# Two decoder layers on one core: the last feed-forward part for six of eight batches moved into the second cross-attention's last batch, and another way into that cross-attention

### What does this kernel compute?

```python
x = x + _L0_attn_ref(_layernorm(x), ...)
x = x + _L0_xattn_ref(_layernorm(x), ctx_768, ...)      # first cross-attention, 16 heads of 8
x = x + _L0_ffn_ref(_layernorm(x), ...)
x = x + _L1_attn_ref(_layernorm(x), ...)                # four gated recurrent layers
x = x + _L1_xattn_ref(_layernorm(x), ctx_768, ...)      # second cross-attention
x = x + _L1_ffn_ref(_layernorm(x), ...)                 # last feed-forward part

def _L1_xattn_ref(x, context, g_x, b_x, g_c, b_c, Wq, Wk, Wv, Wo):   # 16 heads of 64
    xn = layer_norm(x, g_x, b_x)                        # x: (8, 56, 128)
    cn = layer_norm(context, g_c, b_c)                  # context: (8, 1500, 96)
    q, k, v = xn @ Wq, cn @ Wk, cn @ Wv                 # each split into heads
    attn = softmax(einsum('bhid,bhjd->bhij', q, k) / sqrt(64))
    return einsum('bhij,bhjd->bhid', attn, v) @ Wo      # heads joined again

def _L1_ffn_ref(x, w_gate, w_up, w_down):               # 128 -> 512 -> 128
    # _bitlinear: activations rounded to 8 bits by row, weights to three levels
    gate = silu(_bitlinear(x, w_gate))
    up = _bitlinear(x, w_up)
    return _bitlinear(gate * up, w_down)
```

### What was edited?

Queries of batch 0 are cast on ScalarE straight from PSUM, in two halves; batch 1 gets products of its own (`heads_second`), `heads_rest` covers the six other batches, and its last three heads stand in the loop's first two steps. The context of batch 1 is turned ahead of the first products, and the squares of its normalisation are placed otherwise in the recurrent layers. Several transfers by way of DRAM become one from SBUF to SBUF, in the first cross-attention too. The output projection, the addition, the turn, the normalisation and the quantisation of batches 0 to 5 (three tiles) stand in the last batch of the loop. The last two batches follow behind it, and the steps of all four tiles are interleaved with them. The `stream` products of these stretches are left out.

```diff
+EARLY_TILES = 3
+PAIR = ((0, 1), (2, 3), (6, 7), (0, 1))
+X_HEADS, X_TURN, X_ROOT = 4, 5, 8
...
+REST = (13, 15, H)
...
-g1s = room(PQ, 0, (2, I1))
+g1s = [room(PQ, 0, (2, I1))[:, 0, :], room(PQ, 0, (2, I1))[:, 1, :], room(PO, TT * C, (1, I1))[:, 0, :]]
+def part_of(t):
+    return int(t >= EARLY_TILES)
+def tiles_of(part):
+    return (EARLY_TILES, TT) if part else (0, EARLY_TILES)
...
         k, u = n % 2, 2 * n + h
         own = slice(HALF * h, HALF * h + HALF)
         sp.wait_ge(on("lb_made"), u + 1)
-        sp.dma_start(scratch[k, 0:3, own].rearrange("t (g n) -> g t n", n=GW), SH[h][:, :, :]).then_inc(on("sh_stored"), 16)
+        sp.dma_start(scratch[k, 2, own].rearrange("(g n) -> g n", n=GW), SH[h][:, 2, :]).then_inc(on("sh_stored"), 16)
+        if u:
+            sp.wait_ge(on("qs_loaded"), 32 * u)
+            sp.wait_ge(on("lb_loaded"), 16 * u)
+        for t in range(2):
+            sp.dma_start(QS[n % 3][96 + t:97 + t, 2 * h:2 * h + 2].rearrange("p j h q -> p (j h q)").bitcast(F32), SH[h][:, t, :]).then_inc(on("qs_loaded"), 16)
         sp.wait_ge(on("sh_stored"), 16 * (u + 1))
-        if u:
-            sp.wait_ge(on("qs_loaded"), 16 * u)
-            sp.wait_ge(on("lb_loaded"), 16 * u)
-        sp.dma_start(QS[n % 3][96:98, 2 * h:2 * h + 2].rearrange("p j h q -> p (j h q)").bitcast(F32), scratch[k, 0:2, own]).then_inc(on("qs_loaded"), 16)
...
         sp.wait_ge(on("sh1_ready"), b + 1)
-        sp.dma_start(rows1[b % 2].rearrange("t (r c) -> r t c", r=NR), SH1[:, 0:2, :]).then_inc(on("row_stored"), 16)
-        sp.wait_ge(on("row_stored"), 16 * (b + 3) if b else 32)
-        sp.dma_start(QH[k][CC:CA, :].bitcast(F32), rows1[b % 2, 0:1]).then_inc(on("row_loaded"), 16)
-        sp.dma_start(QL[k][CC:CA, :].bitcast(F32), rows1[b % 2, 1:2]).then_inc(on("row_loaded"), 16)
+        for t, row in enumerate((QH[k], QL[k])):
+            sp.dma_start(row[CC:CA, :].bitcast(F32), SH1[:, t, :]).then_inc(on("row_loaded"), 16)
...
             sp.wait_ge(on("u_copied"), 2 * (B + b))
-            sp.dma_start(scratch[k, 3:4, :], UB[CC:CA, :]).then_inc(on("den_out"), 16)
-            sp.wait_ge(on("den_out"), 16 * e)
-            sp.dma_start(DN8[:, :], scratch[k, 3, :].rearrange("(g n) -> g n", n=NR)).then_inc(on("den_in"), 16)
+            sp.dma_start(DN8[:, :], UB[CC:CA, :]).then_inc(on("den_in"), 16)
...
+    def heads_second(half, src):
+        pe.wait_ge(on("qt_copied0"), half + 1)
+        for h in range(8 * half, 8 * half + 8):
+            last = mm(bank(6 + half, Q, Q * (h % 8))[0:CA, :], KG[:, h, :], src[:, Q:2 * Q], start=True, stop=True)
+        last.then_inc(on("qt_made"), 1)
...
     def heads_rest(h, src):
-        pe.wait_ge(on("qt_copied%d" % (h % 2 if h < 2 else 1)), 1 if h < 2 else h)
-        mm(bank(6 + h % 2, N - Q)[0:CA, :], KG[:, h, :], src[:, Q:N], start=True, stop=True).then_inc(on("qt_made"), 1)
+        pe.wait_ge(on("qt_copied1"), h + 1)
+        mm(bank(6 + h % 2, N - 2 * Q)[0:CA, :], KG[:, h, :], src[:, 2 * Q:N], start=True, stop=True).then_inc(on("qt_made"), 1)
...
     def first_rows(r):
         pe.wait_ge(on("ct_high"), 2)
-        pe.wait_ge(on("q_cast"), 1)
+        pe.wait_ge(on("q_cast"), 1 if r < 3 else 2)
+        if r == 0:
+            pe.wait_ge(on("ct_split"), 3)
...
         pe.wait_ge(on("p_split"), g + 1)
         if kt == 0:
             pe.wait_ge(on("c_split"), b + 1)
+            pe.wait_ge(on("qt_copied1"), 2 + H)
...
+    BE = 2 * EARLY_TILES
+    def early_heads(kt):
+        if kt == 0:
+            pe.wait_ge(on("u_normal"), B + BE)
+        last = out_heads(1, 0, BE, range(X_HEADS * kt, X_HEADS * kt + X_HEADS), 0)
+        if kt == H // X_HEADS - 1:
+            last.then_inc(on("xo_made"), 1)
+    def x_turn(part):
+        pe.wait_ge(on("ln_in"), 6 + part)
+        t0, t1 = tiles_of(part)
+        for t in range(t0, t1):
+            last = flip(bank(1 + 4 * part, C, C * (t - t0))[0:TOK, :], X[:, TOK * t:TOK * t + TOK])
+        last.then_inc(on("tail_pe"), 1)
+    def xq_turn(part):
+        pe.wait_ge(on("tail_dve"), 3 * part + TAIL_DVE["xq_quant"] + 1)
+        t0, t1 = tiles_of(part)
+        for t in range(t0, t1):
+            last = flip(bank(1 + 4 * part, 56, 56 * (t - t0)).bitcast(BF16), xq1[:, t, :], identb)
+        last.then_inc(on("tail_pe"), 1)
+    def gate_up(t):
+        pe.wait_ge(on("tail_act"), 3 * part_of(t) + TAIL_ACT["xq_copied"] + 1)
+        if t == 2:
+            pe.wait_ge(on("u_copied"), 4 * B)
+        if t == 3:
+            pe.wait_ge(on("y_out"), 1)
+        for n in range(2):
+            last = mm(bank(PAIR[t][n], I1)[0:TOK, :], xqT[:, t, :], f1T[:, n, :, :], start=True, stop=True)
+        last.then_inc(on("gu1_made"), 1)
+    def tq_turn(t):
+        pe.wait_ge(on("tq_quant"), t + 1)
+        for j in range(4):
+            last = flip(bank(PAIR[t][0], 56, 64 * j).bitcast(BF16), tq1[:, 128 * j:128 * j + 128], identb)
+        last.then_inc(on("tq_turned"), 1)
+    def down(t):
+        pe.wait_ge(on("tq_copied"), t + 1)
+        for j in range(4):
+            last = mm(bank(PAIR[t][1], C)[0:TOK, :], tqT[:, j, :], f1T[:, 2, j, :], start=(j == 0), stop=(j == 3))
+        last.then_inc(on("d1_made"), 1)
...
     def attend1(src):
         pe.wait_ge(on("k_ones"), 3)
-        ahead = [0, 2, 3, 5, 6, 8, 10]
+        ahead = [0, 0, 1, 3, 4, 6, 8]
         for r in range(NR):
             first_rows(r)
+            if r < 2:
+                heads_second(r, src)
             for h in range(ahead[r - 1] if r else 0, ahead[r]):
                 heads_rest(h, src)
         flip_max(0)
-        for h in range(ahead[-1], H):
+        for h in range(ahead[-1], REST[0]):
             heads_rest(h, src)
-        turn01(1)
         pe.wait_ge(on("k_ones"), 4)
         for b in range(B):
             for kt in range(KT):
                 early, late = row_steps(b)
                 scores(b, kt)
-                if b == 0 and kt < 2:
-                    pe.wait_ge(on("qt_copied1"), 1 + H)
-                    stream(2 - kt, 6)
                 if kt in early and b + 1 < B:
                     row_step(b + 1, early[kt][1])
+                if b == 0 and kt < 2:
+                    for h in range(REST[kt], REST[kt + 1]):
+                        heads_rest(h, src)
...
-        for kt in range(KT - LAG, KT):
-            values(B - 1, kt)
-        last_batch(1)
+                if b == B - 1 and kt < H // X_HEADS:
+                    early_heads(kt)
+                if b == B - 1 and kt == X_TURN:
+                    x_turn(0)
+        xq_turn(0)
+        values(B - 1, KT - 2)
+        gate_up(0)
+        values(B - 1, KT - 1)
+        gate_up(1)
+        finish(1, B - 1, "den")
+        gate_up(2)
+        finish(1, B - 1, "spread")
...
     norm(4, X[:, :])
-    stream(3, 2)
+    turn(1, 0, 2)
     pe.wait_ge(on("yx_ready"), 1)
     pe.wait_ge(on("vo_copied"), 2)
     heads_first(T1[:, :])
-    stream(2, 3)
     attend1(T1[:, :])
+    tq_turn(0)
     pe.wait_ge(on("u_normal"), 2 * B)
-    out_heads(1, B - 1, B, range(H)).then_inc(on("xo_made"), 1)
...
+    out_heads(1, BE, B, range(H), 4).then_inc(on("xo_made"), 1)
+    down(0)
+    x_turn(1)
+    tq_turn(1)
+    down(1)
+    xq_turn(1)
+    gate_up(3)
+    for t in range(2, TT):
+        tq_turn(t)
+        down(t)
...
     def heads_first():
-        act.wait_ge(on("qt_made"), 2)
-        fn(QT[:, 0, HALF:HQ], bank(7, HALF)[0:CA, :], ACT.Copy).then_inc(on("qt_copied1"), 1)
-    def heads_rest():
-        for h in range(H):
-            act.wait_ge(on("qt_made"), h + 3)
-            fn(QT[:, 1:B, Q * h:Q * h + Q], bank(6 + h % 2, N - Q)[0:CA, :].rearrange("p (b q) -> p b q", b=B - 1), ACT.Copy).then_inc(on("qt_copied1"), 1)
+        for half in range(2):
+            act.wait_ge(on("qt_made"), half + 1)
+            fn(QH[0][:, HALF * half:HALF * half + HALF], bank(6 + half, HALF)[0:CA, :], ACT.Copy).then_inc(on("q_cast"), 1)
+    def heads_second():
+        for half in range(2):
+            act.wait_ge(on("qt_made"), half + 3)
+            fn(QT[:, 1, HALF * half:HALF * half + HALF], bank(6 + half, HALF)[0:CA, :], ACT.Copy).then_inc(on("qt_copied1"), 1)
+    def heads_rest(heads):
+        for h in heads:
+            act.wait_ge(on("qt_made"), h + 5)
+            fn(QT[:, 2:B, Q * h:Q * h + Q], bank(6 + h % 2, N - 2 * Q)[0:CA, :].rearrange("p (b q) -> p b q", b=B - 2), ACT.Copy).then_inc(on("qt_copied1"), 1)
...
-            act.wait_ge(on("qt_copied1"), 1 + H if n else 1)
+            act.wait_ge(on("qt_copied1"), 2 + H if n > 1 else 2)
...
+    def x_root(part):
+        t0, t1 = tiles_of(part)
+        act.wait_ge(on("tail_dve"), 3 * part + TAIL_DVE["t_var"] + 1)
+        fn(tst[:, 2, t0:t1], tst[:, 1, t0:t1], ACT.Ln, scale=1.0 / C, bias=col_eps[0:TOK, 0:1]).then_inc(on("tail_act"), 1)
+        act.wait_ge(on("tail_act"), 3 * part + TAIL_ACT["t_log"] + 1)
+        fn(tst[:, 3, t0:t1], tst[:, 2, t0:t1], ACT.Exp, scale=-0.5).then_inc(on("tail_act"), 1)
+    def xq_copy(part):
```

(218 more changed lines are left out.)

47 lines of the change are left out of this document (11 added, 36 removed).

### What does the profiler show before the change?

The page is one execution under the profiler, slowest core; times in us unless marked ns, Lnnn a source line. Parts: engine busy times, 40 slices in busy tenths (PEclk is TensorE's granted clock), DMA queues, the critical chain, the costliest instruction groups (busy, mean ns, idle before and its releaser), DMA issues.

```text
span 881.5 us, 10566 instructions
## 1 busy us (share of the span) xinstructions
PE 811.6 (92%) x3727; PEld 571.9 (65%) x3727; DVE 611.0 (69%) x895; ACT 540.5 (61%) x1008; POOL 246.4 (28%) x150
## 2 busy tenths in 40 slices
PE   4788999999999999878888899999999999999986
PEld 2455565566565656546777656888888888888653
DVE  1947889899899984476767785766767767551137
ACT  1343666666666561255777648797897978777211
POOL 4250000000000002000000103676767767678400
PEclk9889999999999999999999999999999999999987
DMA  5626536445436111610000000110101100000000
GB/s 132 140 59 139 118 91 142 107 100 135 110 90 137 41 35 37 215 35 18 1 0 1 4 24 4 28 36 14 48 2 48 34 16 22 2 23 23 1 0 11
DMA packets 48203, 48.98 MB, mean 56 GB/s; under 512 B 32110, under 2 KB 41782, under 8 KB 48149
## 3 DMA queue, kind: packets, MB, share of 16 engines
q1 hardware_dynamic: 42885, 45.71, 21.2%
q10 hardware_dynamic: 5265, 2.60, 1.2%
HBM read 28.67 MB, written 0.50 MB: 33 GB/s over the span
## 4 chain that ended last, share of the span: by engine, by line
PE 68%; DVE 15%; ACT 7%; DMA 6%; issue 2%; POOL 1%; ACTq 0%; POOLq 0%; SPq 0%; DVEq 0%
PE ps L913 13%; PE ps L757 11%; PE ps L850 5%; DMA scratch<-SH 5%; PE ps L1136 4%; PE ps L897 4%; PE ps L898 4%; PE ps L899 4%; PE ps L743 3%; PE ps L935 3%; PE ps L721 3%; PE ps L644 3%; DVE MX L1744 2%; DVE prob_room L1786 2%; DVE MXC L1717 1%
## 5 line engine op out<-in xcount | busy, mean ns | idle before, releaser
L634 POOL TENSOR_TENSOR PL<-P,PH 125x896 fp32r<-125x896 f32 x96 | 208.9, 2176 | 110.7 <-ACT PH L1420 110.6
L757 PE MATMUL ps<-prob_room,CX 125*97 125x448 f32 (+1 forms) x384 | 175.4, 539 | 0.0
L1294 ACT ACTIVATE prob_room<-ps,col_top 125x448 f32<-125x448 f32 x192 | 119.5, 632 | 45.2 <-PE ps L743 45.0
L1786 DVE SCALAR_TENSOR_TENSOR prob_room<-prob_room 125x448 f32<-125x448 f32 x192 | 112.1, 618 | 24.5 <-ACT prob_room L1294 15.9
L1717 DVE TENSOR_REDUCE MXC<-ps 128x2 f32<-128x1000 f32 (+1 forms) x77 | 88.3, 1147 | 53.4 <-PE ps L850 53.3
L1417 ACT ACTIVATE P<-ps,col_top 125x896 f32<-125x896 f32 x96 | 96.9, 1009 | 42.4 <-PE ps L899 41.9
L1744 DVE TENSOR_REDUCE MX<-ps 112x1 f32<-112x1500 f32 x64 | 109.3, 1711 | 12.0 <-PE ps L721 11.4
L743 PE MATMUL ps<-QS,KS 98*125 98x224 f32 x384 | 115.5, 383 | 1.1 <-DMA QS<-scratch 1.0
L743 PEld LDWEIGHTS ps<-QS,KS 98*125 98x125 f32 x384 | 69.8, 187 | 58.1 <-issue 46.4
L1420 ACT ACTIVATE PH<-ps,col_top 125x896 fp32r<-125x896 f32 x96 | 96.0, 1000 | 0.0
L622 POOL MEMSET CTH<- 1x1500 f32 x2 | 2.6, 1343 | 260.5 <-PE ps L743 260.5
(11 more groups left out here) (378 smaller groups left out, 1456.7 us busy)
## 6 DMA issues: line engine op xcount, KB each, us to landing
KS<-KH SPq DMA_DIRECT2D x64, 187.5 KB, 3.7
RB<-scratch SPq DMA_DIRECT2D x14, 448.0 KB, 4.0
KS<-KL SPq DMA_DIRECT2D x32, 187.5 KB, 4.0
raw<-in_ctx_dram SPq DMA_DIRECT2D x8, 562.5 KB
CX<-in_ctx_dram SPq DMA_DIRECT2D x7, 562.5 KB
prob_room<-scratch SPq DMA_DIRECT2D x16, 224.0 KB, 3.1
wide_room<-in_L_attn_Whg_dram SPq DMA_DIRECT2D x4, 768.0 KB, 7.7
prob_room<-in_L_attn_Wo_dram SPq DMA_DIRECT2D x4, 384.0 KB, 8.2
```

Of the source, the lines that this page charges most:

```text
L634: pool.tensor_tensor(PL[g % 3][:, :, :], P1[g % 2][:, :, :], PH[g % 3][:, :, :].bitcast(F32), ALU.subtract).then_inc(on("p_split"), 1)
L757: mm(bank(6 + half, n)[0:CA, :], CX0[b % 4][:, kt, :], P[:, i % PB, 0:n], start=(kt == 0), stop=(kt == KT - 1)).then_inc(on("p_used"), 1)
L1294: fn(P[:, i % PB, 0:HALF], bank(3 + i % SB, HALF)[0:KP, :], ACT.Exp, bias=col_top[0:KP, 0:1]).then_inc(on("p_made"), 1)
L1786: stt(P[:, i % PB, 0:HALF], P[:, i % PB, 0:HALF], TOP_EXP, LB[half][0:KP, :], ALU.min, ALU.max).then_inc(on("p_clipped"), 1)
```

### How fast was the old version?

| | |
|---|---|
| time, median of 3 | 883.29 us (883.08 to 885.53) |
| profiled execution, own time | 883.26 us |
| its span in the trace | 881.5 us |
| TensorE busy | 811.6 us (92%) |
| VectorE busy | 611.0 us (69%) |
| ScalarE busy | 540.5 us (61%) |
| GpSimd busy | 246.4 us (28%) |

### What did the forecast say?

TensorE was taken to bound the second loop, and VectorE what remains behind it. A net 13 us off from the loop and its end, plus 4 us on the way in, made 17 us less: 866 us, range 859 to 875.

### Did it help?

The edit saved 1.3% of the run time.

| | before | after |
|---|---|---|
| time, median | 883.18 us (881.97 to 885.53, 4 runs) | 872.54 us (866.14 to 876.86, 4 runs) |
| profiled execution, own time | 883.26 us | 872.05 us |
| its span in the trace | 881.5 us | 870.3 us |

The two kernels ran on the same chip. The ratio is 0.9873, with a 95% interval of 0.9842 to 0.9905. The times after spread over 10.7 us, those before over 3.6.

What follows compares the result with a forecast made beforehand.

Steps and rivals of the forecast that it cites:

- The stretch behind the loop: Behind the second loop: VectorE sets what remains, with four tiles at about 4.4 us; 31 us instead of 54.4.
- The growth of the loop: Second loop's last batch: output projection of six batches and turns of three tiles add 10 us, since TensorE is full.
- The way in: Between first projections and first scores, 23.7 us before: earlier casts and one head fewer start the scores about 4 us sooner.
- The transfers and squares: Single DMA hops in the first loop and squares moved in the recurrence: counted as nothing.
- The strongest way to a slower kernel: Behind the loop, without fillers TensorE's clock falls and interleaved steps wait; end keeps 54.4 us, 889 us total; slower 0.05.

### Why was the prediction right, and where its sum was off?

The forecast was 866.0 us with a range of 859 to 875; the kernel took 872.54 us. Side and range hold. The forecast gain was 17 us and the measured one 10.6; VectorE's work beside GpSimd in the last batch cost more than the difference (9.0 us between two profiled spans, shown below).

**The main cause of the gain** is the tail: with the output projection and the preparation of six batches in the last batch, and the four tiles' steps interleaved with the last two batches, 32.5 us stand behind the loop's last values where there were 54.4. The kernel with the tail alone took 875.98 us, 8.2 us under the kernel before it ran beside; the kernel with the new way in alone took 882.04 against 884.12 us, a difference that its interval doesn't tell from none.

**The stretch behind the loop, forecast at 31 us** as a chain of VectorE's steps (four tiles at 4.4 us and the narrow preparation of the fourth), was 32.5 us. The size was nearly right, the mechanism only in part, and that is some luck. Of the chain of waits behind the loop VectorE holds 13.4 us and TensorE as much, since TensorE's clock was 0.50 for most of it; VectorE waited 2.88 us for the output projection of the last two batches, which has no term in the forecast. With GpSimd's work cut the clock held up to 844 us; there VectorE holds 19.5 us of the chain and TensorE 3.0, as the forecast had it, and the stretch was 28.3 us.

**The growth of the loop, forecast at 10 us**, is the term that was mis-sized. The early projection (four times 2.26 us) and the turn added 9.3 us to the last exponential's time, as forecast. But the last values came another 5.3 us late (10.6 us behind those of before, where 9.3 less the 4.0 won on the way in make 5.3). The forecast counted TensorE's own work and gave VectorE's work on the early tiles in the last batch no term; VectorE had been busy for only 19.05 of 40 us near the loop's end. It isn't free: GpSimd works there for most of the time, and VectorE's multiplications and scalings that start inside one of its operations last until about its end (its reductions do not). The quantisation of three tiles took 9.9 us, where that of four tiles took 3.9 us before, when GpSimd was idle. TensorE's order puts the turn of these tiles ahead of the last two value passes, so TensorE stood still for 3.83 us; then its granted clock fell from 1.00 to 0.50, the lower of its two levels (1.2 GHz), and the two value passes took 2.31 and 2.25 us instead of 1.22.

That GpSimd's work beside VectorE is the cause is shown by the run in which GpSimd formed 16 of 448 columns in five steps: the quantisation took 3.3 us, the values ended 4.8 us sooner, the clock held, and the kernel took 862.23 us, 3.8 us under the forecast. Between the two profiled spans 9.0 us hang on this overlap: 4.8 as stall and slow value passes, 4.2 as the clock behind the loop. Two other ways of mending it brought no gain in the median. Products that nothing reads, put in where TensorE idles, kept the clock at 1.00 up to 856 us, but left the quantisation at 9.9 us: 873.03 us. In the one trace of that run they took 5.7 us off behind the last exponential, and a clock that fell on the way in took it back. Moving the early tiles' turn and the first gate products behind the last values took TensorE's stall ahead of them away; but the first tile's table load and sigmoid then stood behind the values too, TensorE idled for 2.28 us there, its clock fell all the same, and the kernel took 876.15 us.

The Trainium skill, "GPSIMD Engine Reference", section "Key points", says that GpSimd shares its SBUF interfaces with VectorE and contends with VectorE instructions in a two-port mode or with two SBUF inputs. The trace agrees for the operations with two SBUF inputs (112x384: 0.56 us alone, 2.17 us beside GpSimd). The one-input scalings were slowed too, from 0.17 to 0.36 us up to 1.42 to 2.17 us, and the reductions were not (0.55 us either way); no trace shows in which mode an operation runs.

**The way in, forecast at 4 us sooner**, was right in the profile after: 2.75 us between projections and scores, and 4.0 us at the end of the seventh batch. It holds only where the clock does. The change removes the filler products there. Six kernels with the new way in have a trace, and in two of these traces the clock fell to 0.50 there (the new way in alone, and the kernel with added products near the loop's end); there the scores came 27.0 and 26.9 us after the first projections, 6 us later than with the full clock. The forecast saw this danger behind the loop, but not ahead of it. The tail with the old way in gave times within 2.8 us of each other, the new way in with the old tail 11.8 us apart. Three filler products in one gap there did not bring them together (871.86 us, 864.91 to 873.57), so which part of the spread comes from the way in stays open. The four runs with GpSimd's work cut lay within 1.5 us, with the same way in.

**The transfers and squares, counted as nothing**: the first cross-attention ended 1.25 us sooner, and the recurrence behind it gave 1.6 us back. Right in the sum.

**The strongest way to a slower kernel**, a fallen clock behind the loop and steps that wait for one another, at 889 us: the clock did fall, and behind the loop it cost 4.2 us against the run with GpSimd's work cut; the interleaved steps kept VectorE busy for 4.8 of 6 us at the clock of 0.50 (844 to 850 us), so the stretch shrank all the same.

The profiled spans add up: 4.0 us off by the way in, 9.3 us on by the early work, 5.3 us on by the stall, 21.8 us off behind the loop, together 11.2 us off (881.5 to 870.3).

### What carries over to other kernels?

Before work is moved to an engine that "has room", look at what its neighbour does in that stretch: VectorE's multiplications and scalings from SBUF beside a running GpSimd are to be costed at the rest of the GpSimd operation, one by one, and not at their own time; its reductions kept theirs. In this kernel that made 9.9 us of a chain of nine operations that takes 3.3. When a change removes filler products, read the granted clock behind each of them over several executions, since a clock that holds in one trace may fall in the next.

### What did the runs show of the hardware?

- A VectorE operation on 112 by 3 numbers took 2.17 us beside a GpSimd operation, and 0.23 us without one; one on 112 by 384 took 2.17 and 0.56. A reduction of 112 by 384 took 0.55 us either way.
- GpSimd was held up too: its operation on 125 by 32 numbers took 0.25 us, and 0.59 us when it started 0.08 us into a VectorE multiplication of 0.56 us.
- After 3.83 us of idle time behind a stretch of full activity, TensorE's granted clock was 0.50 for the next 6 us, in which it was busy throughout.
- The executions of one kernel lay 8.7 to 12.1 us apart for each kernel with the new way in and whole GpSimd work, and 2.0 to 5.5 us apart with the old way in. The mean granted clock went with the time (0.985 at 864.91 us and 0.966 at 873.57 us with the filler on the way in).
